# One word per step: how TensorE fetches its PSUM places in the count stage of a graph network

## The chip, the cores and the metric

One core of a Trainium2 chip runs the whole program. The metric is the device time of one execution in microseconds. TensorE multiplies matrices and adds into PSUM (eight banks of 512 float32 in each of 128 partitions), VectorE and ScalarE work on rows, GpSimd issues the gathers, SyncE the plain DMAs. Each engine has a sequencer that takes its instructions in order; besides issuing matmuls, TensorE's sequencer can load words from SBUF into registers (TENSOR_LOAD), calculate with them, and use a register as the address a matmul writes to.

## The reference

Four graph layers over 3125 nodes and 103125 edges sorted by target; the edges are the same in all layers. The sums over neighbours are what the stage of this case prepares:

```python
# layers 0 to 2, each after a layer norm and a relu
messages = (x[src] @ W_msg + b_msg) * att(x[src], x[dst])      # layer 0
aggregated = segment_sum(messages, dst, num_segments=num_nodes)
summed = segment_sum(x[src], dst, num_segments=num_nodes)      # layers 1 and 2
counts = segment_sum(ones, dst, num_segments=num_nodes)
# layer 3: GATv2 attention over the edges, then a feed forward block
```

The kernel builds, once, a matrix of how many edges lead from each source to each target. Layers 0 to 2 then are dense matmuls with that matrix.

## The kernel before

The program is written out by hand, stage after stage, each a block at whose end all engines meet. Semaphores order the work inside a block; no scheduler moves anything. Four stages matter here.

`tables` (up to about 75 us) works out, from the edges, what the next stage needs. `CountTables.vector` ends in `places`, which writes on VectorE the table `c_place`: for each step of the count stage the column of PSUM that its matmul writes to.

`count_matrix` (about 75 to 467 us) is the stage that the change touches. The edges lie in tiles of 128; a step is one tile against one window of five target nodes, 1431 steps in all. For each step VectorE makes two one-hot tables (`x`, called lows in the code, 128 x 128, for the low part of the source; `keys`, 128 x 125, for the rest of the source and the target in its window), sixteen steps at once, in a ring of three. TensorE multiplies the two (L687) and adds the 125 columns into a slot of 128 columns in PSUM. Which slot is known only at run time, so its address comes from a register. Eight steps are a stride (179 strides); before each stride two matmuls of a single column (the `clear` of L663) empty a pair of banks that is to be used next. ScalarE copies one finished pair of banks per stride to `counts` (`read_out`, L694): read-out j waits for stride j - 1, and stride j waits for read-out j - 2. VectorE builds chunk q of the one-hots when chunk q - 3 is used up.

The places reach TensorE through `Registers` (L119 and behind): a load of L114 fetches the words of four strides at once, one group ahead of its use, and the first load stands ahead of everything else on TensorE in this stage. A word of `c_place` holds the places of two steps, one in each half, so a stride needs four words, and a fifth for the pair of banks to clear: 5 words a stride, 20 a load. In front of each first step of a word the lower half is cut out by a register operation (REGISTER_ALU in the order, ALU_OP in the trace), and then a fused one (ISA in the order, FUSED_REGOPS in the trace) multiplies and adds to get the address; in front of each second step one fused operation shifts, multiplies and adds.

Beside this, GpSimd gathers edge attributes (L634, 214 gathers) and SyncE stores them (L622), which has nothing to do with the places. The loads of registers in the attention stage, far behind, take eight words each from the table `regs` (428 in all on TensorE, so the last of its 54 loads has four).

Of the kernel before, what the change touches and what calls it, by code (L numbers as in the profile page):

```python
# [8 lines left out]
I32 = mybir.dt.int32  # L9
I16 = mybir.dt.int16  # L10
ALU = mybir.AluOpType
ACT = mybir.ActivationFunctionType
AX = mybir.AxisListType
ENGINE = mybir.EngineType
# [13 lines left out]
SLOT = 128  # L28
STRIDE = 2 * IN_BANK
PAIRS = 4  # L30
AHEAD = 4
F16_SCALE = 4096.0

# [178 lines left out]
class CountTables:  # L213
# [7 lines left out]
    def __init__(self, k, scope):  # L221
        s = k.s
        n, cols = s.csteps, s.nb * s.w
        self.k = k

        def sb(name, shape, dt=F32):
            return k.sb(scope, name, shape, dt, "right")
        self.key, self.low = sb("c_key", [P, n + 1], F16), sb("c_low", [P, n + 1], F16)
        self.words = STRIDE // 2 + 1
        self.place = sb("c_place", [1, s.strides, self.words], I32)  # L230
        self.out = sb("c_out", [1, s.strides], I32)
        self.lows, self.keys = sb("low_table", [P, P, 2], F16), sb("key_table", [P, cols, 2], F16)

    def stage(self, scope):
        k, s, n = self.k, self.k.s, self.k.s.csteps
        self.kb = -(-s.tiles // P)
        self.last = s.tiles - (self.kb - 1) * P
        self.cuts = [(lo, min(n, lo + 397)) for lo in range(0, n, 397)]
        kb, tiles = self.kb, s.tiles

        def sb(name, shape, dt=F32):
            return k.sb(scope, name, shape, dt)
        self.src, self.dst = sb("src_rows", [P, 2, kb, P], I32), sb("dst_rows", [P, 2, kb, P], I32)
        self.tile_no, self.step = sb("tile_no", [P, tiles]), sb("step", [P, 16])
        self.iota, self.far = sb("iota", [P, P]), sb("far", [P, s.nb * s.w])
        self.number = sb("number", [P, n], F16)
        self.part = sb("part", [P, 2, kb, P], I32)
        self.diff = sb("diff", [P, 4, kb, P], F16)
        self.dst_diff = sb("dst_diff", [P, kb, P])
        self.end, self.ends = sb("end", [P, kb], I32), sb("ends", [P, kb])  # L250
        self.before = sb("before", [P, kb, n], F16)
        self.shifts, self.near = sb("shifts", [P, n]), sb("near_key", [P, 2, 397])
        self.ones = sb("ones", [P, 1], F16)
        whole = s.strides * STRIDE
        self.window, self.halves = sb("c_window", [1, whole], I32), sb("c_halves", [1, 2, whole // 2], I32)
        self.fill, self.early = sb("c_fill", [1, s.strides], I32), sb("c_early", [1, s.strides])
        self.clear, self.pair, self.column = (sb(x, [1, s.strides], I32) for x in ("c_clear", "c_pair", "c_column"))
        self.blank, self.dst_here, self.src_here, self.numbers_here, self.tables_here = (k.flag(x) for x in (
            "c_blank", "c_dst_here", "c_src_here", "c_numbers_here", "c_tables_here"))
        self.before_ready, self.summed, self.lows_kept, self.emptied = (k.flag(x) for x in (  # L260
            "c_before", "c_summed", "c_lows_kept", "c_emptied"))
        self.v = k.flag("c_vector")
# [91 lines left out]
    def places(self, e):  # L354

        s, v = self.k.s, self.v
        assert STRIDE * PAIRS == 32 and SLOT == 128
        wide = STRIDE * s.w
        for j in range(2):  # L360
            e.tensor_scalar(self.halves[:, j, :], self.window[:, j::2], STRIDE * PAIRS - 1, 7 + 16 * j,
                                 ALU.bitwise_and, ALU.logical_shift_left).then_inc(*v.up())
        e.tensor_scalar(self.fill[:, :], self.window[:, ::STRIDE], 3, None, ALU.logical_shift_right).then_inc(*v.up())
        t = v.n
        e.wait_ge(v.sem, v.at(t))
        e.tensor_tensor(self.place[:, :, 0:STRIDE // 2], *(self.halves[:, j, :].rearrange(
            "p (a b) -> p a b", b=STRIDE // 2) for j in range(2)), ALU.bitwise_or).then_inc(*v.up())
        for to, more in ((self.clear, 1), (self.pair, PAIRS - 1)):
            e.tensor_scalar(to[:, :], self.fill[:, :], float(more), None, ALU.add).then_inc(*v.up())
        e.tensor_scalar(self.early[:, :], self.fill[:, :], 1.0, float(wide * (s.fills - 1)),  # L370
                                 ALU.is_lt, ALU.mult).then_inc(*v.up())
        t = v.n
        e.wait_ge(v.sem, v.at(t))
        e.tensor_scalar(self.place[:, :, STRIDE // 2], self.clear[:, :], PAIRS - 1, None, ALU.bitwise_and).then_inc(*v.up())
        e.tensor_scalar(self.pair[:, :], self.pair[:, :], PAIRS - 1, 16, ALU.bitwise_and, ALU.logical_shift_left).then_inc(*v.up())
        e.scalar_tensor_tensor(self.early[:, :], self.fill[:, :], float(wide), self.early[:, :],
                                        ALU.mult, ALU.add).then_inc(*v.up())
        t = v.n
        e.wait_ge(v.sem, v.at(t))
        e.tensor_scalar(self.column[:, :], self.early[:, :], -float(wide), None, ALU.add).then_inc(*v.up())  # L380
        t = v.n
        e.wait_ge(v.sem, v.at(t))
        e.tensor_tensor(self.out[:, :], self.column[:, :], self.pair[:, :], ALU.bitwise_or).then_inc(*v.up())
# [197 lines left out]
def count_matrix(k, c, counts, room):  # L581
# [5 lines left out]
    s, w = k.s, k.s.w  # L587
    keep, ring, cols = c.KEEP, 3, s.nb * s.w
# [6 lines left out]
    with ExitStack() as scope:  # L595
        def sb(name, shape, dt=F32):
            return k.sb(scope, name, shape, dt)
        lows = room.bitcast(F16)[:, 0:ring * keep * P].rearrange("p (r n v i) -> p r n v i", r=ring, n=keep // 2, i=2)
        keys = sb("keys", [P, ring, keep // 2, cols, 2], F16)
# [8 lines left out]
        flat = k.psum[:, :, :].rearrange("p b n -> p (b n)")  # L608
# [4 lines left out]
        with k.nc.Block() as block:  # L613
# [46 lines left out]
            @block.tensor  # L660
            def _(e):
                def clear(bank):
                    return e.matmul(bank, none[:, 0:P], none[:, 0:1], start=True, stop=True, skip_group_check=True)  # L663
                words = Registers(k, ENGINE.PE, c.place[0:1, :, :].rearrange("p a b -> p (a b)"),
                                  s.strides * c.words, (SLOT * 31 << 16) + SLOT * 31, AHEAD * c.words)
                e.wait_ge(consts.sem, consts.at(1))
                for i in range(BANKS):
                    e.matmul(k.bank[i], none[:, 0:P], none[:, :], start=True, stop=True, skip_group_check=True)
                    last = clear(k.bank[i][:, 511:512])
                last.then_inc(*cleared.up())  # L670
                for j in range(s.strides):
                    if j % AHEAD == 0:
                        of_strides = words.take(j * c.words)
                    place = of_strides[j % AHEAD * c.words:(j % AHEAD + 1) * c.words]
                    ahead = place[STRIDE // 2].with_bounds(min_val=0, max_val=PAIRS - 1)
                    if j >= 2:
                        e.wait_ge(copied.sem, copied.at(j - 1))
                    two = k.psum[:, bass.ds(2 * ahead, 2), :]
                    for i in range(2):
                        clear(two[:, i, 511:512])  # L680
                    if j % per == 0:
                        e.wait_ge(hots.sem, hots.at(2 * (j // per) + 2))
                    for i in range(j * STRIDE, min(s.csteps, (j + 1) * STRIDE)):
                        word = place[i // 2 - j * STRIDE // 2]
                        at = (word >> 16 if i % 2 else word & 0xffff).with_bounds(min_val=0, max_val=SLOT * 31)
                        hot = (slice(None), i // keep % ring, i % keep // 2, slice(None), i % 2)
                        last = e.matmul(flat[:, bass.ds(at, cols)], lows[hot], keys[hot], start=False, stop=True,  # L687
                                        skip_group_check=True)
                    last.then_inc(*counted.up())

# [1531 lines left out]
```

## Time and profile before

| | us |
|---|---|
| runs shown, median (lowest to highest) | 2434.68 (2434.32 to 2440.28) |
| the profiled execution's own time | 2434.58 |
| its span, first to last instruction | 2432.8 |
| TensorE busy in the span | 1774.1 (73%) |
| VectorE busy | 1529.2 (63%) |
| GpSimd busy | 1132.5 (47%) |
| ScalarE busy | 942.8 (39%) |
| L687, the counting matmuls (1431) | 280.4 busy |
| L694, the read-outs (181) | 181.3 busy, 237.0 idle ahead of them |
| L656, one-hot tables (90 of each kind) | 109.9 busy and 172.0 idle for `x` |

The span is that of one profiled execution; 1.8 us lie around it. Busy time of matmuls is modelled, as they run in a pipeline, so a TensorE that looks busy need not be at its peak. Its record is split: PE are the matmuls, PEld the loads of weights that belong to them, and operations marked PEldq are its sequencer's own. These last are not counted as busy time and show in the views by line.

### The profile page before, as it was taken

Reading aid. Unit: us, or ns where it says so; the run is one execution under the profiler, and the core shown is the slowest. Engines: PE = TensorE matmul, PEld = TensorE weight load, DVE = VectorE, ACT = ScalarE, POOL = GpSimd, SP = SyncE. Lnnn points to the kernel's source line nnn. Section 1 sums busy time; section 2 is a strip of 40 time slices with the busy share of each in tenths; the row PEclk is TensorE's granted clock in tenths of the full one; section 3 lists DMA queues with packets and bytes.
Section 4 is the critical chain, followed back from the end, with each engine's and each line's share of the span. In section 5 each row is a group of like instructions: output and inputs, shape, how many; then the busy total and the mean of one; then the engine's idle time right before and its main releaser. Section 6 shows DMA issues by size and latency. Waiting matters only on the chain. (4 is left out here: it accounts for less than half of the span.)

```text
span 2432.8 us, 33729 instructions
## 1 busy us (share of the span) xinstructions
PE 1774.1 (73%) x10020; PEld 1372.3 (56%) x10020; DVE 1529.2 (63%) x3283; ACT 942.8 (39%) x2179; POOL 1132.5 (47%) x1085
## 2 busy tenths in 40 slices
PE   4688888599857998695466777777777776776755
PEld 1444444355426887573345666666666666666654
DVE  5655555467564322417656777877777777787886
ACT  0344444367433341313003434434443443463535
POOL 1477772000000000000477777777777777777710
PEclk9555555589978999796678889888898888888876
DMA  2222221100000240000333333333333333333210
GB/s 65 86 92 96 92 95 38 30 1 0 7 27 20 79 122 1 1 4 16 110 92 97 96 98 93 87 92 92 96 97 98 92 94 86 92 96 97 69 42 27
DMA packets 112587, 165.10 MB, mean 68 GB/s; under 512 B 25953, under 2 KB 72257, under 8 KB 112417
## 3 DMA queue, kind: packets, MB, share of 16 engines
q0 software_dynamic: 34624, 74.75, 12.5%
q1 hardware_dynamic: 77792, 88.20, 11.1%
q8 instruction: 93, 1.52, 0.3%
q14 instruction: 78, 0.63, 0.1%
HBM read 143.92 MB, written 18.94 MB: 67 GB/s over the span
## 5 line engine op out<-in xcount | busy, mean ns | idle before, releaser
L1658 POOL DMA_INDIRECT rows<-x_l,src x856 | 881.6, 1030 | 709.9 <-DMA rows<-L_gnn_b 449.4
L1727 PE MATMUL psum<-both,node_hot 128*128 128x144 f32 x1712 | 307.8, 335 | 200.6 <-DVE both L1922 174.5
L1727 PEld LDWEIGHTS psum<-both,node_hot 128*128 128x128 f32 x1712 | 267.1, 224 | 226.8 <-issue 195.2
L1674 PE MATMUL psum<-w_e,edges 128*128 128x272 f32 x856 | 328.3, 471 | 65.8 <-DVE z L1835 41.9
L1676 PEld LDWEIGHTS psum<-x_r,hot 128*128 128x128 f32 x1712 | 314.6, 225 | 52.2
L1676 PE MATMUL psum<-x_r,hot 128*128 x1712 | 312.3, 312 | 0.0
L1835 DVE TENSOR_TENSOR z<-psum,rows 128x544 f32<-128x544 f32 x214 | 154.5, 722 | 238.0 <-issue 173.1
L634 POOL DMA_INDIRECT staged<-edge_t,at_row x214 | 234.8, 1097 | 129.7 <-issue 66.0
L687 PE MATMUL psum<-keys,x 128*128 128x125 f16 x1431 | 280.4, 283 | 10.3 <-issue 1.4
L694 ACT ACTIVATE counts<-psum (+1 forms) x181 | 181.3, 1002 | 237.0 <-PE psum L687 203.8
L1784 ACT ACTIVATE apart<-iota,minus_rel 128x128 f32<-128x128 f32 x828 | 262.0, 386 | 0.1
L1060 PE MATMUL psum<-halves,counts 128*128 128x257 f16 (+1 forms) x1875 | 214.1, 276 | 28.8 <-PEq L1077 24.9
L687 PEld LDWEIGHTS psum<-keys,x 128*128 128x128 f16 x1431 | 148.4, 104 | 124.1 <-issue 15.0
L656 DVE TENSOR_TENSOR x<-low_table,c_low 128x2048 f16<-128x2048 f16 x90 | 109.9, 1221 | 172.0 <-PE psum L687 172.0
L1060 PEld LDWEIGHTS psum<-halves,counts 128*128 128x128 f16 (+1 forms) x1875 | 185.8, 99 | 57.1 <-issue 25.7
L1674 PEld LDWEIGHTS psum<-w_e,edges 128*128 128x128 f32 x856 | 163.8, 232 | 71.6 <-issue 44.4
L1080 POOL MEMSET halves<- 128x6425 f16 x1 | 5.5, 5457 | 338.4 <-SPq L1077 338.4
L1940 DVE TENSOR_TENSOR acc<-acc,psum 128x144 f32 x428 | 128.6, 301 | 42.1 <-DVE acc L1940 6.4
L1848 DVE TENSOR_REDUCE alpha<-z 128x32 f32<-128x544 f32 x214 | 152.5, 713 | 1.3 <-issue 0.2
L1841 DVE SCALAR_TENSOR_TENSOR z<-z,att 128x512 f32<-128x512 f32 x214 | 146.9, 686 | 1.1
L1922 DVE TENSOR_TENSOR both<-rows,weight 128x512 f32<-128x512 f32 x214 | 144.1, 681 | 0.2 <-ACT weight L1771 0.2
L873 PE MATMUL psum<-att,nodes 128*128 128x391 f32 x400 | 134.8, 499 | 4.0 <-DVE att L827 4.0
(301 smaller groups left out, 2120.8 us busy)
## 6 DMA issues: line engine op xcount, KB each, us to landing
rel_row<-e_rel_rows SPq DMA_DIRECT2D x53, 512.0 KB
rows<-x_l,src POOLq DMA_INDIRECT x856
e_edges<-staged SPq DMA_DIRECT2D x53, 256.0 KB
edges<-e_edges SPq DMA_DIRECT2D x53, 256.0 KB
edge_part<-edge_t SPq DMA_DIRECT2D x22, 576.0 KB
staged<-edge_t,at_row POOLq DMA_INDIRECT x214
x_r<-x_l SPq DMA_DIRECT2D x1, 1632.0 KB
new<-e_new_before SPq DMA_DIRECT2D x12, 128.0 KB
```

Source lines behind the costliest of these rows:

```text
L634: e.indirect_dma_start(staged[:, at, :], None, edge_rows, bass.IndirectOffsetOnAxis(ap=at_row[:, g:g + 1], axis=0)).then_inc(*staged_here[ ...
L687: last = e.matmul(flat[:, bass.ds(at, cols)], lows[hot], keys[hot], start=False, stop=True, skip_group_check=True)
L694: return e.activation(counts[:, :, column].rearrange("p h (a j) -> p h a j", j=w), pair.rearrange("p b (a n) -> p (b a) n", n=SLOT)[:, 0:f ...
L1060: last = e.matmul(ps, counts[:, i, b * P:b * P + rows], halves[:, i, :], start=i == 0, stop=i == s.nb - 1)
L1658: e.indirect_dma_start(rows[:, g % ring, j * ROW:(j + 1) * ROW], None, k.xl, bass.IndirectOffsetOnAxis(ap=src[:, at:at + 1], axis=0)).then ...
L1674: e.matmul(pair[:, j // 2, :], edges[:, g % 8, :], w_e[:, j:j + 2, :].rearrange("p j f -> p (j f)"), start=True, stop=False)
L1676: final = e.matmul(pair[:, j // 2, j % 2 * ROW:(j % 2 + 1) * ROW], hot[:, two, j * P:(j + 1) * P], node_rows[j // 2], start=False, stop=j ...
L1727: final = e.matmul(to, near_hot[:, at, j, :], both[:, at, j, :], start=j % 2 == 0, stop=j % 2 == 1)
L1784: e.activation(apart[:, u % 2, j, :], iota[:, :], ACT.Abs, bias=minus_rel[:, 4 * u + j:4 * u + j + 1]).then_inc(*far.up())
L1835: e.tensor_tensor(z[:, g % 2, :].rearrange("p (b f) -> p b f", b=2), pair_of(g), rows_at(g).rearrange("p (b f) -> p b f", b=2), ALU.add).t ...
L1841: e.scalar_tensor_tensor(heads, heads, 0.0, att_of(k, 4), ALU.max, ALU.mult).then_inc(*leaky.up())
L1848: e.tensor_reduce(alpha[:, b.two, :, g - b.first, :], z[:, g % 2, :].rearrange("p (v h c) -> p v h c", v=4, h=HEADS), AX.X, ALU.add).then_ ...
```

## The change

Each step's place becomes a word of its own, already multiplied into columns, and the ninth word of a stride is the column distance of the pair of banks to clear. A stride needs 9 words in place of 5. A load fetches three strides (27 words; 18 in the last) in place of four, when they are used and no longer a group ahead. On VectorE the two operations that made the halves and the one that joined them become one.

```diff
-AHEAD = 4
+AHEAD = 3
...
-        self.words = STRIDE // 2 + 1
+        self.words = STRIDE + 1
...
-        for j in range(2):
-            e.tensor_scalar(self.halves[:, j, :], self.window[:, j::2], STRIDE * PAIRS - 1, 7 + 16 * j,
-                                 ALU.bitwise_and, ALU.logical_shift_left).then_inc(*v.up())
+        e.tensor_scalar(self.place[:, :, 0:STRIDE], self.window[:, :].rearrange("p (a b) -> p a b", b=STRIDE),
+                             STRIDE * PAIRS - 1, 7, ALU.bitwise_and, ALU.logical_shift_left).then_inc(*v.up())
...
-        e.tensor_tensor(self.place[:, :, 0:STRIDE // 2], *(self.halves[:, j, :].rearrange(
-            "p (a b) -> p a b", b=STRIDE // 2) for j in range(2)), ALU.bitwise_or).then_inc(*v.up())
...
-                words = Registers(k, ENGINE.PE, c.place[0:1, :, :].rearrange("p a b -> p (a b)"),
-                                  s.strides * c.words, (SLOT * 31 << 16) + SLOT * 31, AHEAD * c.words)
+                words = c.place[0:1, :, :].rearrange("p a b -> p (a b)")
+                last_slot = (STRIDE * PAIRS - 1) * SLOT
...
                     if j % AHEAD == 0:
-                        of_strides = words.take(j * c.words)
+                        of_strides = k.values(ENGINE.PE, words, j * c.words, min(s.strides, j + AHEAD) * c.words,
+                                              last_slot)
...
-                    two = k.psum[:, bass.ds(2 * ahead, 2), :]
                     for i in range(2):
-                        clear(two[:, i, 511:512])
+                        clear(flat[:, 512 * i + 511:][:, bass.ds(ahead, 1)])
...
-                        word = place[i // 2 - j * STRIDE // 2]
-                        at = (word >> 16 if i % 2 else word & 0xffff).with_bounds(min_val=0, max_val=SLOT * 31)
                         hot = (slice(None), i // keep % ring, i % keep // 2, slice(None), i % 2)
-                        last = e.matmul(flat[:, bass.ds(at, cols)], lows[hot], keys[hot], start=False, stop=True,
+                        last = e.matmul(flat[:, bass.ds(place[i - j * STRIDE], cols)], lows[hot], keys[hot], start=False, stop=True,
                                         skip_group_check=True)
```

On TensorE, at a load and the stride behind it, stood before (L663 are the two clears, L687 the steps, ISA a fused register operation):

```order
L114 TENSOR_LOAD c_place
L663 ISA
L663 MATMUL psum<-none 128x1
L663 ISA
L663 MATMUL psum<-none 128x1
L687 REGISTER_ALU
L687 ISA
L687 MATMUL psum<-keys,x 128x125
L687 ISA
L687 MATMUL psum<-keys,x 128x125
L687 REGISTER_ALU
```

and now, where four lines less make the same lines L661 and L683:

```order
L114 TENSOR_LOAD c_place
L661 ISA
L661 MATMUL psum<-none 128x1
L661 ISA
L661 MATMUL psum<-none 128x1
L683 ISA
L683 MATMUL psum<-keys,x 128x125
L683 ISA
L683 MATMUL psum<-keys,x 128x125
```

The REGISTER_ALU ahead of each first step of a word is gone, and one fused operation stands ahead of each matmul. TensorE's list has 6228 rows before and 5527 now; 716 register operations fewer, 15 loads more.

At the start of the stage, still on TensorE, stood (L668 clears a whole bank, eight times, each with an L663 behind it):

```order
L660 UNCONDITIONAL_BRANCH
L114 TENSOR_LOAD c_place
L668 MATMUL psum<-none 128x512
L663 MATMUL psum<-none 128x1
```

and now:

```order
L658 UNCONDITIONAL_BRANCH
L666 MATMUL psum<-none 128x512
L661 MATMUL psum<-none 128x1
```

The first load has moved behind the clearing of the eight banks, directly ahead of the first stride.

## Rows read from the trace of the kernel before

**Rows 1.** Waits, 84 to 466 us: who waited for whom, us, times, longest

```profile
ACT counts L694 <- PE psum L687: 203.4, 175, 2.8
...
PEld psum L663 <- issue: 66.3, 43, 1.9
```

**Rows 2.** A window: its length, engines' busy us and instructions, granted clock, DMA

```profile
200.00:300.00 100.00, 80.95 (x456) 47.42 (x456) 53.81 (x46) 45.73 (x46) 76.96 (x71) 0.50 0.28 93
```

**Rows 3.** TensorE's sequencer on L687, whole span: count, ns min/median/max, first and last start

```profile
L687 PEldq FUSED_REGOPS  x1431: 42/42/84, 79.1 to 465.5; - x179
...
L687 PEldq ALU_OP  x716: 32/32/42, 79.0 to 465.4; - x179
```

**Rows 4.** Timeline of single weight loads: start us, us; two clears, then three steps

```profile
203.10 0.10 PEld L663 LDWEIGHTS psum<-none 128*128 128x128 f16 x1
...
203.22 0.10 PEld L663 LDWEIGHTS psum<-none 128*128 128x128 f16 x1
...
203.43 0.10 PEld L687 LDWEIGHTS psum<-keys,x 128*128 128x128 f16 x1
...
203.58 0.10 PEld L687 LDWEIGHTS psum<-keys,x 128*128 128x128 f16 x1
...
203.80 0.11 PEld L687 LDWEIGHTS psum<-keys,x 128*128 128x128 f16 x1
```

**Rows 5.** Register operations ahead of these: first step, second step, first clear, second clear

```profile
L687 PEldq FUSED_REGOPS  x1: 42/42/42, 203.3 to 203.3; - x1
...
L687 PEldq FUSED_REGOPS  x1: 73/73/73, 203.5 to 203.5; - x1
...
L663 PEldq FUSED_REGOPS  x1: 69/69/69, 203.0 to 203.0; - x1
...
L663 PEldq FUSED_REGOPS  x1: 46/46/46, 203.1 to 203.1; - x1
```

**Rows 6.** Register loads: attention stage (whole span), count stage (84 to 460 us)

```profile
L114 PEldq TENSOR_LOAD <-regs x54: 332/591/617, 1178.9 to 2281.1; - x54
...
L114 PEldq TENSOR_LOAD <-c_place x43: 1357/1362/1777, 85.9 to 451.4; - x43
```

**Rows 7.** One load, and the first weight load behind it in the timeline

```profile
L114 PEldq TENSOR_LOAD <-c_place x1: 1357/1357/1357, 208.3 to 208.3; - x1
...
209.84 0.10 PEld L663 LDWEIGHTS psum<-none 128*128 128x128 f16 x1 [1.46 <-issue]
```

**Rows 8.** Start of the stage: its first two loads, then rows of the timeline

```profile
L114 PEldq TENSOR_LOAD <-c_place x2: 1371/1458/1545, 75.6 to 77.3; - x2
...
77.16 0.10 PEld L668 LDWEIGHTS psum<-none 128*128 128x128 f16 x1 [6.41 <-issue]
...
81.10 1.00 ACT L694 ACTIVATE counts<-psum  x1 [32.09 <-PE psum L663]
82.47 1.00 ACT L694 ACTIVATE counts<-psum  x1 [0.36 <-PE psum L687]
...
82.34 0.31 PE L663 MATMUL psum<-none 128*128 128x1 f16 x2
```

**Rows 9.** Groups on VectorE, 53.6 to 58 us: shapes, count, busy us, mean ns, idle

```profile
L361 DVE TENSOR_SCALAR c_halves<-c_window 1x716 int32<-1x716 int32 x2 | 1.0, 518 | 0.0
L366 DVE TENSOR_TENSOR c_place<-c_halves 1x716 int32<-1x716 int32 x1 | 0.9, 893 | 0.0
```

**Rows 10.** VectorE's timeline, the tables of one chunk (two strides)

```profile
199.74 1.23 DVE L656 TENSOR_TENSOR x<-low_table,c_low 128x2048 f16<-128x2048 f16 x1 [1.33 <-PE psum L687]
200.88 1.20 DVE L656 TENSOR_TENSOR keys<-key_table,c_key 128x2000 f16<-128x2000 f16 x1
```

**Rows 11.** Timeline of the clearing of whole banks, one after the other

```profile
78.55 0.59 PE L668 MATMUL psum<-none 128*128 128x512 f16 x1
...
79.00 0.59 PE L668 MATMUL psum<-none 128*128 128x512 f16 x1
```

**Rows 12.** SyncE's stores of the gathered edges: count, ns, first and last start

```profile
L622 SPq DMA_DIRECT2D e_edges<-staged x54: 319/320/328, 90.9 to 387.4; - x54
```

More of the change, by code:

```diff
@@ L254, in stage @@
         whole = s.strides * STRIDE
-        self.window, self.halves = sb("c_window", [1, whole], I32), sb("c_halves", [1, 2, whole // 2], I32)
+        self.window = sb("c_window", [1, whole], I32)
         self.fill, self.early = sb("c_fill", [1, s.strides], I32), sb("c_early", [1, s.strides])
@@ L373, in places @@
         e.wait_ge(v.sem, v.at(t))
-        e.tensor_scalar(self.place[:, :, STRIDE // 2], self.clear[:, :], PAIRS - 1, None, ALU.bitwise_and).then_inc(*v.up())
+        e.tensor_scalar(self.place[:, :, STRIDE], self.clear[:, :], PAIRS - 1, 10, ALU.bitwise_and,
+                             ALU.logical_shift_left).then_inc(*v.up())
         e.tensor_scalar(self.pair[:, :], self.pair[:, :], PAIRS - 1, 16, ALU.bitwise_and, ALU.logical_shift_left).then_inc(*v.up())
@@ L672, in _ @@
                     if j % AHEAD == 0:
-                        of_strides = words.take(j * c.words)
+                        of_strides = k.values(ENGINE.PE, words, j * c.words, min(s.strides, j + AHEAD) * c.words,
+                                              last_slot)
                     place = of_strides[j % AHEAD * c.words:(j % AHEAD + 1) * c.words]
-                    ahead = place[STRIDE // 2].with_bounds(min_val=0, max_val=PAIRS - 1)
+                    ahead = place[STRIDE].with_bounds(min_val=0, max_val=(PAIRS - 1) * 1024)
                     if j >= 2:
                         e.wait_ge(copied.sem, copied.at(j - 1))
-                    two = k.psum[:, bass.ds(2 * ahead, 2), :]
                     for i in range(2):
-                        clear(two[:, i, 511:512])
+                        clear(flat[:, 512 * i + 511:][:, bass.ds(ahead, 1)])
                     if j % per == 0:
```

## The prediction

> **What bounds the kernel now.** I read the waits of the count stage first (84 to 466 us of the span). ScalarE, which copies finished pairs of banks out, stood idle 203 us for TensorE's matmuls of L687; nobody else is late [rows 1]. So TensorE's instruction stream sets the stage. Next I asked whether its array or its sequencer is late. The windows show the array at a granted clock of 0.50 (1.2 GHz) [rows 2], but the sequencer's records tell more: 1431 fused register operations and 716 plain ALU operations belong to L687 alone [rows 3], and the weight loads start in their rhythm. The two steps of a word start 0.15 us apart, the next word's first step 0.22 later, so a pair takes about 0.36, and the two one-column clears start 0.12 apart [rows 4]. What differs between these is the register work ahead of each: one fused operation of 73 ns for the second place of a word, 42 ns plus an ALU operation of 32 for the first, 69 and 46 for the two clears [rows 3, 5]. Taking the own work from the spacing leaves the same rest for each single operation: 0.15 - 0.073 = 0.077 and 0.125 - 0.046 = 0.079 (the view rounds to 0.12). So a step costs its register operation plus 0.078 us, and each further register operation its own time plus about 0.06 (0.22 - 0.042 - 0.078 - 0.032 = 0.07). The sequencer is the bound; the array follows it.
>
> The other part of the stream is the register loads of c_place: 43 of them between 84 and 466 us, 20 words each, 1.36 us in the middle [rows 6]. Nothing goes out meanwhile: one of 1.357 us leaves the weight loads idle for 1.46 us [rows 7], where a clear behind a step otherwise leaves 0.04 to 0.05. In all 43 such gaps the waits count 66.3 us, 1.54 each [rows 1], so a load costs 1.50 on average: 1.36, a restart of 0.06, and some 0.08 because part of the loads ran longer (up to 1.78).
>
> **The change, part by part**, for 179 strides of 8 steps.
>
> Steps. The ALU operation (716) goes, and the second step's shift too; every step now has multiply and add alone, which is the 42 ns form that already stands behind each ALU operation. A step then costs 0.042 + 0.078 = 0.12 us in place of 0.36 / 2 = 0.18: 8 x 0.06 = 0.48 us a stride. The first clear now has the form of the second, 46 ns in place of 69: 0.02 more. 0.50 x 179 = **-90 us**. From below the bound is the ALU operation alone at its own 32 ns with nothing around it plus the shift: 716 x 0.032 + 715 x 0.031 = -45; nothing in the rows supports so little, since the spacing of 0.22 against 0.15 was measured.
>
> Loads. 895 words (179 x 5) become 1611 (179 x 9). What does a word cost? TensorE's loads of the attention stage (eight words each, the last four) took 591 and 332 ns; 20 words took 1362 [rows 6]. That is 65 and 64 ns a word, a straight line, so 27 words take 1.36 + 7 x 0.064 = 1.81 us. With the restart and the same stretch in proportion a load costs 1.50 + 0.45 + 0.02 = 1.97. There are 60: the first falls under the clearing of the banks, 58 full ones and one of 18 words (1.37) stand in the way: 58 x 1.97 + 1.37 = 115.6 us, against 43 x 1.50 = 64.4 before: **+51 us**. Unstretched it would be +47; with a stretch of 0.2 each, +58.
>
> One rule of the Trainium skill speaks against the change here. The row shows 64 to 68 ns a word. "Runtime: NRT & Kernel Launch", section "Instruction fetch mechanics", puts a register load at about 200 ns a register even in bulk. By that, 716 more words would cost 143 us and the kernel would be slower by some 50; the rows of this very kernel differ by a factor of three, on the same engine, so the measurement decides and I give that figure no chance.
>
> Start of the stage. Before, the first load (1.55 us) stands ahead of the clearing of the banks, whose first weight load starts at 77.16 [rows 8]; now the clearing goes first, from about 75.9, and the first load runs while the array clears. The first read-out (81.10) waits for the clearing, the third stride waits for that read-out (82.34 [rows 8]), so the chain moves up by up to 1.3 us: **-1.2**.
>
> VectorE, ahead of the stage. Two operations of 518 ns and one of 893 that make the packed words [rows 9] give way to one over 1432 elements. At the rate of the first two it takes 0.9 to 1.0, at that of the third 1.8: a gain between 0.1 and 1.0 on a chain that the stage waits for: **-0.8**.
>
> Odd delays. Between the regular spacings the rows of the stage hold short extra gaps; they go by the number of instructions, which falls by a tenth: **-1**.
>
> Sum: -90 + 51 - 1.2 - 0.8 - 1 = **-42 us**. The profiled execution took 2434.58 us and spans 2432.8; its time is the median of the runs (2434.68) within 0.1, so the forecast is **2392 us**.
>
> What is late next? Per stride the sequencer will need 0.96 + 0.25 for steps and clears and a third of 1.97, 1.86 us on average. ScalarE's read-outs, back to back, follow 1.36 us apart (81.10, 82.47 [rows 8]); VectorE needs 2.4 us for the tables of two strides, with 1.33 of idle [rows 10], against 3.7. Within three strides without a load the sequencer asks for a stride each 1.21 us, faster than 1.36, but a stride waits only for the read-out two behind it, and the next load gives ScalarE 1.9 us to catch up: no cost. The array: a clear of 512 columns and one of a single column take 0.45 us together at the lower clock (78.55 to 79.00 [rows 11]), 0.88 ns a column, so 125 columns take 0.11, under 0.12, and the clears leave more room. GpSimd's gathers and SyncE's stores behind them go at their own pace and end at 387 [rows 12], while the stage will end near 424, so they stay hidden with 35 us to spare. The stages behind start from a barrier and move up as a whole.
>
> **Rivals.**
>
> *The supply of instructions becomes the bound (slower).* Now a pair of steps is seven instructions in 0.36 us, 51 ns each. Afterwards it is six in 0.24, 40 ns each. If TensorE cannot take them faster than one per 51 ns, a step costs 0.153: savings of 8 x 0.027 + 0.02 = 0.24 a stride, -42 us, against +51 for loads: 2434.6 - 42 + 51 - 2 = **2441**. It ends slower once a step costs more than about 0.147 us. For it: the odd delays. Against it: the second clear, three instructions in 0.12 us [rows 4]. Once in a stride is not 24 times in a row, so 5 in 100.
>
> *The array becomes the bound.* The array needs at most what a stride takes now, about 1.75 us (two clears 0.27, eight steps 1.45), since it keeps pace with that. If it were no faster than that, the loads would still hide part of it, as queued matmuls run on: between 1.86 a stride (no loss, 2392) and 1.75 + 0.66 (nothing hidden), which is 2434.6 + 51 - 3 = 2483. Against it: the 0.11 a step above. 2 in 100.
>
> *The fast end is smaller (about no change).* Steps of 0.145 to 0.15, or loads of 2.5 us in place of 1.81, each take the whole gain; the straight line through 4, 8 and 20 words speaks against the second. 2 in 100.
>
> *The change doesn't do what it says.* One load would have to be split, or the register operations stay. In the order one load stands for three strides and one register operation ahead of each matmul; no chance left.
>
> **How the numbers follow.** The forecast has 91 in 100. Its own spread: loads +47 to +58, the step 0.115 to 0.125 us (7 us either way), odd delays up to 5 us more if the denser stream makes more of them, VectorE 0 to 1. Together about -50 to -33: **2384 to 2402**. The rivals lie outside (9 in 100), so the range stays at that. 0.3% is 7.3 us, about what a measurement of this kernel can tell from no change. Faster by more needs a gain over 7.3: 0.92. Within: 0.03. Slower: 0.05.
>
> **What would show it.** In the profile after: no ALU operations of L683 on TensorE's sequencer, 1431 fused ones near 42 ns, weight loads 0.12 us apart; 60 loads of c_place near 1.81 us, and gaps near 1.9 between strides; ScalarE still waiting for TensorE, the stage ending near 424 us, GpSimd's part unchanged. Wrong would be: weight loads 0.15 or more apart, loads over 2.2 us, TensorE waiting for a read-out at most strides, or SyncE's last store after the last count.

## The result

The changed kernel takes 2601.15 us (median of 9 runs) against 2434.99 us (10 runs of the kernel before): ratio 1.0683, 95% interval 1.0671 to 1.0695 (one of the nine runs, at 2671.07 us, fell into a slower state and is not in the ratio). It is 166 us slower; 42 us faster was forecast.

The waits of its count stage, 84 to 633 us (who waited for whom, us, times, longest), beside [rows 1]:

```profile
PEld psum L661 <- issue: 332.7, 63, 7.0
ACT counts L690 <- PE psum L683: 332.0, 68, 7.1
```

ScalarE still waits for TensorE. The idle time of the weight loads ahead of the clears, where the register loads stand, was 66.3 us and is 332.7: 266 us more, of which about 100 are given back elsewhere. The register loads themselves, against [rows 6] (whole span; count, ns min/median/max, first and last start):

```profile
L114 PEldq TENSOR_LOAD <-c_place x60: 2345/6370/6932, 76.7 to 625.7; - x60
```

In the middle a load of 27 words takes 6.37 us, where the prediction had 1.81. The smallest value is the key: four loads in a row, read one by one, and the last one of 18 words:

```profile
L114 PEldq TENSOR_LOAD <-c_place x1: 6719/6719/6719, 206.6 to 206.6; - x1
...
L114 PEldq TENSOR_LOAD <-c_place x1: 6806/6806/6806, 217.1 to 217.1; - x1
...
L114 PEldq TENSOR_LOAD <-c_place x1: 2356/2356/2356, 227.8 to 227.8; - x1
...
L114 PEldq TENSOR_LOAD <-c_place x1: 6743/6743/6743, 233.9 to 233.9; - x1
...
L114 PEldq TENSOR_LOAD <-c_place x1: 4264/4264/4264, 625.7 to 625.7; - x1
```

The steps did what was forecast, and slightly more. The sequencer's operations on the steps, against [rows 3], and three weight loads in a row, against [rows 4]:

```profile
L683 PEldq FUSED_REGOPS  x1431: 37/37/42, 79.5 to 632.3; - x179
L683 PEld LDWEIGHTS psum<-keys,x x1431: 96/105/150, 80.3 to 632.3; 128*128 128x128 f16 x179
```

```profile
203.52 0.10 PEld L683 LDWEIGHTS psum<-keys,x 128*128 128x128 f16 x1
...
203.63 0.10 PEld L683 LDWEIGHTS psum<-keys,x 128*128 128x128 f16 x1
...
203.75 0.10 PEld L683 LDWEIGHTS psum<-keys,x 128*128 128x128 f16 x1
```

No ALU operation is left, and a step comes every 0.115 us (the median over all starts; the timeline rounds): its operation of 0.037 plus the 0.078 that the prediction worked out. From the first to the last step's weight load the stage took 384.9 us before (80.7 to 465.6) and takes 552.0 now: 167 us more, which is the whole loss. With 266 us more in the gaps, the rest of the stage gave back 99.

### The profile page after: what moved, and what is told of

It is laid out like the page before. It is cut to its first block and busy times, and to the rows that moved or that the text cites. A ratio compares the mean times of both kernels' runs of the same rounds, so it can differ in the third digit from the quotient of the medians.

```text
span 2597.7 us, 33026 instructions
## 1 busy us (share of the span) xinstructions
PE 1683.5 (65%) x10020; PEld 1367.1 (53%) x10020; DVE 1529.4 (59%) x3281; ACT 944.0 (36%) x2179; POOL 1118.5 (43%) x1085
## 5 line engine op out<-in xcount | busy, mean ns | idle before, releaser
L632 POOL DMA_INDIRECT staged<-edge_t,at_row x214 | 219.9, 1028 | 129.4 <-issue 66.5
L661 PE MATMUL psum<-none 128*128 128x1 f16 x366 | 57.2, 184 | 321.3 <-issue 289.0
L661 PEld LDWEIGHTS psum<-none 128*128 128x128 f16 x366 | 38.2, 105 | 341.2 <-issue 332.9
L683 PE MATMUL psum<-keys,x 128*128 128x125 f16 x1431 | 201.7, 284 | 0.4
L683 PEld LDWEIGHTS psum<-keys,x 128*128 128x128 f16 x1431 | 148.6, 104 | 25.6 <-issue 1.3
```

Of the source, the lines that this page charges most:

```text
L632: e.indirect_dma_start(staged[:, at, :], None, edge_rows, bass.IndirectOffsetOnAxis(ap=at_row[:, g:g + 1], axis=0)).then_inc(*staged_here[ ...
L683: last = e.matmul(flat[:, bass.ds(place[i - j * STRIDE], cols)], lows[hot], keys[hot], start=False, stop=True, skip_group_check=True)
```

## The experiments

Theory A, from the rows above: a register load moves four words at once where it starts at a multiple of 16 bytes (about 0.27 us for the four), and what is left over behind the last four goes word by word; a load that starts elsewhere goes word by word throughout, about 0.236 us each. The rivals: B, long loads are slow whatever their place; C, a load waits for work of the stride ahead of it, since its words are used at once and no longer a group later.

**e1: aligned starts, still 27 words.** One unused word stands behind each three strides, so each group starts 112 bytes behind the last. VectorE now writes the places, and the words for the clears, in two operations each, one for the whole groups and one for the rest (not shown).

```diff
-        self.place = sb("c_place", [1, s.strides, self.words], I32)
+        self.group = AHEAD * self.words + 1
+        self.place = sb("c_place", [1, -(-s.strides // AHEAD) * self.group], I32)
...
+                        at = j // AHEAD * c.group
-                        of_strides = k.values(ENGINE.PE, words, j * c.words, min(s.strides, j + AHEAD) * c.words,
+                        of_strides = k.values(ENGINE.PE, words, at, at + min(s.strides - j, AHEAD) * c.words,
                                               last_slot)
```

> The changed kernel with one unused word behind each three strides, so that every load starts at a multiple of 16 bytes; still 27 words are loaded, 60 times. Theory A (a load moves four words at once, about 0.27 us, where they lie in one 16-byte unit, and one word at a time, about 0.236 us, where the load doesn't start at such a unit): each load takes 2.35 us, as every fourth does in the changed kernel (6 x 0.271 + 3 x 0.236); 44 loads lose about 4.2 us each, so about 2601 - 184 = 2417 us. Theory B (a load of more than some 20 words is slow, whatever its place): loads stay at 6.4 us or all go there, 2600 us or more. Theory C (the load waits for something of the stride ahead of it, since its words are now used at once): loads stay as they are, 2600 us.

Measured: 2419.82 us (one run; before on the same chip 2436.59). The loads of e1, 84 to 440 us:

```profile
L114 PEldq TENSOR_LOAD <-c_place x58: 2338/2343/2784, 82.2 to 436.3; - x58
```

All 58 went to 2.34 to 2.78 us, 2.34 in the middle. B and C, which let them stay at 6.4, fall: the number of words is the same and they are used at the same place. Moving the words in memory took about 181 us away (2601.15 to 2419.82).

**e2: the unused word is loaded too.** 28 words, a multiple of four; VectorE sets the unused word to zero (not shown).

```diff
-                        of_strides = k.values(ENGINE.PE, words, at, at + min(s.strides - j, AHEAD) * c.words,
+                        of_strides = k.values(ENGINE.PE, words, at, at + c.group if j + AHEAD <= s.strides else at + (s.strides - j) * c.words,
                                               last_slot)
```

> The same padded table, and the unused word is loaded too: 28 words, seven whole units of 16 bytes. Theory A: each load takes 7 x 0.271 = 1.90 us, though it loads a word more; 59 x 0.45 less than with 27 words, about 2390 us, 45 under the kernel before. Theory B: 28 x 0.236 = 6.6 us a load, 2615 us. Theory C: as in the changed kernel, 2600 us.

Measured: 2389.11 us against 2436.59, ratio 0.9807 (0.9776 to 0.9838): 47 us faster than the kernel before. Its loads, six in a row in the quiet part of the stage (379 to 412 us), and the gap of one of them in the timeline of weight loads:

```profile
L114 PEldq TENSOR_LOAD <-c_place x6: 1871/1876/1887, 379.3 to 407.7; - x6
```

```profile
204.50 0.23 PEld L675 LDWEIGHTS psum<-none 128*128 128x128 f16 x2 [1.96 <-issue]
```

The idle time is the load ahead of it (1.88 us) and 0.08 more, where [rows 7] had 0.10. One more word makes each load 0.47 us shorter (1.88 against 2.34), which no price per word can do: three single words, 0.7 us, became one more unit of 0.27. With loads near the length that was forecast (1.88 us against 1.81) the time is near the forecast of 2392 us, so the load's price carried the miss, and the errors of the other terms are small in sum.

**e3: four strides, in loads of 20 and 16 words.** 36 words, 144 bytes a group; no filling is needed.

```diff
-AHEAD = 3
+AHEAD = 4
...
-                        of_strides = k.values(ENGINE.PE, words, j * c.words, min(s.strides, j + AHEAD) * c.words,
-                                              last_slot)
+                        lo, hi = j * c.words, min(s.strides, j + AHEAD) * c.words
+                        of_strides = k.values(ENGINE.PE, words, lo, lo + 20, last_slot)
+                        of_strides += k.values(ENGINE.PE, words, lo + 20, hi, last_slot)
```

> The changed kernel with four strides to a group, nine words each (36 words, 144 bytes, so each group starts at a multiple of 16 bytes), fetched by two loads of 20 and 16 words. Theory A: 1.36 and 1.09 us, 45 times, with two restarts of 0.06: 116 us in all against 118 with 28 words, so about 2388 us. Theory B allows this too (no load is longer than 20 words). Theory C: the loads stand where they are used, as in the changed kernel, and stay near 0.24 us a word: 2750 us.

Measured: 2394.42 us, ratio 0.9822 (0.9797 to 0.9847). One group's two loads:

```profile
L114 PEldq TENSOR_LOAD <-c_place x2: 1102/1232/1362, 410.8 to 412.2; - x2
```

The load of 16 words takes 1.10 us and that of 20 takes 1.36, as A says (the value between is their mean). The last group has three strides, so its second load has only seven words, and it takes nearly as long as 16:

```profile
L114 PEldq TENSOR_LOAD <-c_place x1: 1067/1067/1067, 419.8 to 419.8; - x1
```

One unit and three single words come to 0.27 + 3 x 0.236 = 0.98 by A. The whole run stands 6 us above A's figure and is not told apart from e2: the intervals overlap. C falls here once more.

**e4: the kernel before, its table moved by one word.** Nothing else is changed.

```diff
-        self.place = sb("c_place", [1, s.strides, self.words], I32)
+        self.place = sb("c_place", [1, s.strides * self.words + 1], I32)[:, 1:].rearrange("p (a b) -> p a b", b=self.words)
```

> The kernel before, with its table of places moved by one word (4 bytes) in SBUF and nothing else changed; still 20 words a load, a group ahead of their use. Theory A: no load starts at a multiple of 16 bytes any more, so each takes 20 x 0.236 = 4.7 us in place of 1.36: 43 x 3.35 = 144 us more, about 2580 us. Theories B and C: no change, 2435 us.

Measured: 2590.43 us (one run). Four bytes cost 154 us. Its loads, 84 to 640 us, against [rows 6], and its waits:

```profile
L114 PEldq TENSOR_LOAD <-c_place x44: 3567/4747/5197, 80.4 to 602.7; - x44
```

```profile
PEld psum L663 <- issue: 214.9, 44, 5.3
```

20 words take 4.75 us in place of 1.36 (20 x 0.237), the last 15 take 3.57 (15 x 0.238). The loads are as long as before and their words are fetched a group ahead as before; neither B nor C allows this.

**e5: the kernel before with three strides to a load.** 15 words, 60 bytes; no other edit.

```diff
-AHEAD = 4
+AHEAD = 3
```

> The kernel before with three strides to a load in place of four and nothing else: two places to a word, 15 words (60 bytes) a load, 60 loads, a group ahead of their use. Theory A (16-byte units where the load starts at one, else word by word): every fourth load starts at a multiple of 16 bytes and takes 3 x 0.271 + 3 x 0.236 = 1.52 us, the others 15 x 0.236 = 3.54; 182 us unstretched against 61, so about 2555 us. Theory B (long loads are slow): 15 words are fewer than 20, 1.02 us each, about 2435 us.

Measured: 2561.01 us (one run; before on the same chip 2431.68). Its loads, 84 to 640 us:

```profile
L114 PEldq TENSOR_LOAD <-c_place x58: 1573/3567/4018, 86.5 to 580.3; - x58
```

Fewer words a load, and slower: one load in four takes 1.57 to 1.60 (one of them 1.89), the others 3.56 to 4.02, the longer ones while the gathers run; the last, of ten words, took 2.40. So the number of strides to a load, an innocent line of the diff, by itself brings 129 us of loss into the kernel before (one run of each), since 4 x 5 words are a multiple of four and 3 x 5 or 3 x 9 are not.

**e6: the table moved by two words.** As e4 with `+ 2` and `[:, 2:]`.

> The kernel before with its table of places moved by two words (8 bytes) in place of one. Theory A with units of 16 bytes alone: as with one word, 4.75 us a load, about 2590 us. Theory A with pairs of words where a load starts at a multiple of 8 bytes: ten pairs of about 0.25 us, 2.5 us a load, about 2485 us.

Measured: 2592.68 us (one run). The middle load takes 4.74 us, like e4's 4.75, so a start at a multiple of 8 bytes gains nothing.

```profile
L114 PEldq TENSOR_LOAD <-c_place x44: 3567/4738/5182, 81.0 to 603.1; - x44
```

That the start and the count decide, and by how much, is shown. Whether the sequencer's own code or the path to memory makes the two forms was not tried.

## Why the prediction was wrong

*Loads: the step that failed.* "... a straight line, so 27 words take 1.36 + 7 x 0.064 = 1.81 us." The points of that line were loads of 4, 8 and 20 words, and all of them started at multiples of 16 bytes and held whole groups of four. The change left both properties, and the line said nothing about that. Three of four loads cost 6.4 to 6.9 us. The term was +51 and measured about +266. The sign of being wrong that the prediction named, loads over 2.2 us, is what came.

The trace of before held two rows that contradict the line, and I passed over both. The count stage's last load on TensorE has the 15 words that are left of 895, and ScalarE's last load has three:

```profile
L114 PEldq TENSOR_LOAD <-c_place x1: 1587/1587/1587, 451.4 to 451.4; - x1
...
L114 ACTq TENSOR_LOAD <-c_out x1: 710/710/710, 441.5 to 441.5; - x1
```

At 0.068 a word they should take 1.02 and 0.20 us. They take 1.59 and 0.71: three units and three single words (3 x 0.27 + 3 x 0.236 = 1.52), and three single words (0.71). ScalarE's eight words take 0.55 at the median of its loads, less than its three. I had taken such long ones for the stretch that other loads show. These two rows tell only what left-over words cost, though: with them 27 words would have been put at 6 x 0.27 + 3 x 0.236 = 2.33 us, which is what e1 measured (2.34). The larger part, the 4 us that a load loses by a start off a multiple of 16 bytes, stands in no row of before, since there every load started at such a multiple. e1 tells the two apart: with 27 words from aligned starts the kernel would still have been 17 us faster than before (2419.82 against 2436.59, one run), and the starts cost the other 181.

*The page that spoke against the change.* I gave the Trainium skill's figure of about 200 ns a register ("Runtime: NRT & Kernel Launch", "Instruction fetch mechanics") no chance, because the rows showed 64 to 68. Word by word the runs show 0.236 us, near the page's figure; the rows of before show nearly only the other form, in which 20 words take 1.36 us. By the page's figure the kernel would have been some 50 us slower, an estimate. That is the right sign, but partly by luck: that estimate charges 716 more words, and the loss came from the starts of the loads. I set the page against the rows without asking in what way the new loads differ from those that the rows showed. The rival "loads of 2.5 us" was also too near the line; with the two rows read rightly it would have been about the forecast, and still far from 6.4.

*What bounds the kernel*: right. The sequencer sets the stage; ScalarE and VectorE wait for TensorE in the changed kernel too, and the time of the loads showed in the stage: in e4, where nothing else changed, the gaps grew by 148.6 us (66.3 to 214.9) and the stage, from first to last step, by 148.3 (85.6 to 618.8). ScalarE's read-outs cost nothing, as forecast: in e2 every gap of the weight loads is its load and at most 0.09 us more.

*Steps*: right in mechanism and nearly in size. The spacing rule (own work plus 0.078) holds to the nanosecond at the median; the operation takes 42 ns, as forecast, in the first two steps of a stride and 37 in the other six, 1073 x 0.005 = 5 us more gain. The clears take 51 ns each where 46 was taken, 2 us less. Of -91 forecast for steps, clears and odd delays, about -99 came, as the difference above; not all of the 8 us between is traced.

*Odd delays*: not told apart from no change. The waits of steps on "issue" shrank to the row below (15.0 us, 77 times, before), but the view lists only the longer idle stretches and counts the regular idle time in them, which ahead of a word's first step was 0.11 us before and is 0.01 now. By the starts of the steps' weight loads, what lies beyond their usual spacing inside the strides adds up to 7.6 us before, 5.8 now and 8.3 in e2.

```profile
PEld psum L683 <- issue: 1.3, 8, 0.2
```

*VectorE*: wrong in size. The one operation over 1432 elements takes 1.63 us (first row below, a group of 53 to 58.5 us), near the slow rate, in place of 1.93 for the three, so 0.3 us was saved where 0.8 was taken. The stage began 0.65 us later than before all the same (second row; 75.63 before). This is not told apart from the spread between runs: e1 and e2, with nearly the same work on VectorE, began at 75.37 and 76.31.

```profile
L360 DVE TENSOR_SCALAR c_place<-c_window 1x1432 int32<-1x1432 int32 x1 | 1.6, 1633 | 0.0
```

```profile
76.28 0.27 DVE L638 MEMSET none<- 128x256 uint32 x1 [4.27 <-PEq L476]
```

*Start of the stage*: the clearing of the banks moved ahead of the first load, as the order shows, and the first read-out came at 80.72 in place of 81.10: 0.4 of the 1.2 forecast, the later beginning included.

*GpSimd's part stays hidden*: right; the last store starts at 372.6 us, earlier than in [rows 12], and far ahead of the last count at 632.

*Rivals.* The supply of instructions and the array as bounds are excluded by the step spacing of 0.115 us in a stage at a granted clock of 0.50.

## What to carry to other kernels

A cost per word read off existing instructions holds for the shape and the place that these instructions had. When a change alters a size from one multiple to another, look for the odd one out in the old trace (the last, shorter load of a series): here it shows what left-over words cost. What no instruction of the old trace does, here a start off a multiple of 16 bytes, it can't price, and a small run such as e4 has to.

Here: give a table that TensorE's sequencer loads into registers starts at multiples of 16 bytes and lengths in multiples of four words, and fill up where they don't fit. One unused word in 28, loaded with the rest, turned 166 us lost into 47 us won.

## What the runs showed that was not expected

A register load from SBUF on TensorE took about 0.27 us for each four words when it started at a multiple of 16 bytes, and about 0.236 us for each word that was left over or when it started elsewhere (20 words: 1.36 us or 4.75 us), with no gain at multiples of 8. On ScalarE only the left-over words were seen (three words 0.71 us, eight 0.55). A load that started elsewhere never went over to the fast form, though whole units lie inside it: 27 words took 27 x 0.236.

On TensorE a fused register operation of a multiply and an add took 42 ns behind an ALU operation. In the changed kernel, where it follows others of its kind, it took 42 ns in the first two steps of a stride and 37 in the other six.
